# Experts, projections and a delta-rule recurrence by quarters of the sequences, with two changes to matmuls in other stages

### What does this kernel compute?

```python
x = x + L0_attn(ln(x)) ; x = x + L0_ffn(ln(x))
x = x + L1_attn(ln(x))            # 16 heads of 8, causal softmax: ctx = probs @ v
# L1_ffn: 8 experts and a shared one, all computed for all tokens (gates are zero where not chosen)
gate = top_k over all (expert, token) scores          # one global choice over all 8192 tokens
out  = sum_e gate[e] * (gelu(xf @ W1[e] + b1[e]) @ W2[e] + b2[e]) + shared
# L2_attn: per sequence, 16 heads, 8x8 state Sm, 256 steps
def step(Sm, (qi, ki, vi, bi)):
    Sk = Sm . ki ;  Sm = Sm + bi * outer(ki, vi - Sk) ;  oi = Sm . qi
h = hidden + o @ Wo ;  h = h + silu(y @ Wg) * (y @ Wu) @ Wd
x = x + L2_ffn(ln(x)) ; x = x + L3_attn(ln(x))
# L3_ffn: 16 experts of width 64, in pairs; y = einsum(h, w2, comb)
```

### What was edited?

`l1_ffn` and `l2_attention` become one function. The routing stays as it was. Then, for each quarter of the tokens (4 chunks, 8 sequences), a stage runs the nine experts over the quarter and another the projections. The recurrence of a quarter is a `DeltaRule` whose VectorE instructions stand between those of the next quarter's expert stage, four blocks to an expert; that of the last quarter stands between those of the first six pairs of chunks of the output part. A block is two time steps: cross terms of the two are worked out ahead (`prepare`), and one block is four dependent VectorE instructions, which give the outputs too. GpSimd adds each expert's result to `x`. In `l1_attention` two heads' context products are issued in turn, on 64 columns each of TensorE's array; in `l3_ffn` the gate spread takes one fp32r product over 64 rows that hold the gates' high part and their rest, which VectorE writes.

```diff
-def l2_recurrence(nc, k, scratch, beta_dram, H, HD, BG, BL):
-    ...
+def l1_ffn_l2_attention(nc, k, w1_dram, w2_dram, x):
+            ...
+            l1f_route(nc, k, w1_dram, x, w, w1_high, w1_rest, n_all, gates)
+            for part in range(PARTS):                     # 4
+                l1f_experts(nc, k, x, w, w1_high, w1_rest, n_all, gates, scratch, part)
+                l2_project(nc, k, x, cuts, n_all, scratch, H, HD, EPS, part)
+        ...
+        ahead = (PARTS - 1) * TRIPS // PARTS              # 6
+        l2_output(nc, k, x, cuts, n_all, scratch, FT, EPS, 0, ahead, PARTS - 1)
+        l2_output(nc, k, x, cuts, n_all, scratch, FT, EPS, ahead, TRIPS, None)
+
+class DeltaRule:
+    H, HD, BG = 16, 8, 8
+    BLOCKS = S // 2                                       # 128
+    RING, GROUP = 8, 4
+    GROUPS, PRE = BLOCKS // GROUP, 4
+    SLOTS = PRE + GROUPS                                  # 36
+    ...
+    def block(self, dve, b):
+        nc, HD = self.nc, self.HD
+        t, slot, cur = slice(2 * b, 2 * b + 2), b % self.RING, b % 2
+        terms, prod = self.terms[:, cur, :, :, :], self.ring[:, 2 * slot:2 * slot + 2, :, :]
+        dve.wait_ge(self.state_ready, b + 1)
+        nc.vector.tensor_tensor(prod.rearrange("p t (a v) k -> p (t a) v k", a=2)[:, :, :, 0:HD], bcast(terms[:, 0, :, :], 1, 4),
+                                bcast(self.mq[:, :, t, :].rearrange("p d t a -> p (t a) d"), 2, HD),
+                                ALU.mult).then_inc(self.products_ready, 1)
+        dve.wait_ge(self.products_ready, b + 1)
+        dve.wait_ge(self.placed, b // self.GROUP + 1)
+        nc.vector.tensor_reduce(self.ur[:, :, t].rearrange("p v t -> p t v"), prod, AX.X,
+                                ALU.add).then_inc(self.errors_ready, 1)
+        dve.wait_ge(self.errors_ready, b + 1)
+        errors = bcast(self.ur[:, 0:HD, t].rearrange("p v t -> p t v"), 3, HD)
+        keys = bcast(self.kk[:, :, t].rearrange("p d t -> p t d"), 2, HD)
+        nc.vector.tensor_tensor(terms[:, 1:3, :, :], errors, keys, ALU.mult).then_inc(self.outer_ready, 1)
+        dve.wait_ge(self.outer_ready, b + 1)
+        nc.vector.tensor_reduce(self.terms[:, 1 - cur, 0, :, :].rearrange("p v k -> p (v k)"),
+                                terms.rearrange("p s v k -> p (v k) s"), AX.X, ALU.add).then_inc(self.state_ready, 1)
+
+    def advance(self, dve, slot):
+        if slot < self.PRE:
+            self.prepare(dve, slot)
+            return
+        for b in range((slot - self.PRE) * self.GROUP, (slot - self.PRE + 1) * self.GROUP):
+            self.block(dve, b)
 ... l1f_experts, VectorE
+                for c in range(CH):                       # 4
+                    for e in range(EX):                   # 9
+                        n, m = c * EX + e, c * E + e
+                        if rule:
+                            rule.advance(dve, n)
+                        if e == E // 2 and c + 1 < CH:
+                            split(c + 1)
+                        dve.wait_ge(y_ready, n + 1)
+                        if n >= 2:
+                            dve.wait_ge(summed, n - 1)
+                        if e < E:
+                            dve.wait_ge(gs_ready, m + 1)
+                            op = nc.vector.scalar_tensor_tensor(wy[:, n % 2, :], bank[4 + n % 2][:, :], b2[:, e:e + 1],
+                                                                gs[:, m % 2, :], ALU.add, ALU.mult)
 ... l1f_experts, TensorE
+                        if n + 1 < CH * EX:
+                            inner(n + 1)
+                        if n >= 2:
+                            pe.wait_ge(wy_ready, n - 1)
+                        pe.wait_ge(hg_ready, (n + 1) * FT)
+                        for j in range(FT):
+                            mm = nc.tensor.matmul(bank[4 + n % 2][:, :], w2[:, e, j, :], hg[:, n % 2, j, :],
+                                                  start=j == 0, stop=j == FT - 1)
 ... l1_attention, context (the second pair of products, over 128 queries, likewise)
-                        nc.tensor.matmul(bank[6 + half][:, b * S:(b + 1) * S], vm[:, 2 * b, half, i * P:(i + 1) * P],
-                                         first, start=b == 0 and i == 0, stop=False)
+                        for half in range(2):
+                            quad = 2 * half + e
+                            ...
+                            nc.tensor.matmul(bank[6 + e][half * 2 * QUAD:(half + 1) * 2 * QUAD, b * S:(b + 1) * S],
+                                             vm[:, 2 * b, quad, i * 2 * QUAD:(i + 1) * 2 * QUAD],
+                                             probs[b][:, (g // 2) * J + j, (g % 2) * S:(g % 2 + 1) * S],
+                                             start=first, stop=False)
 ... l3_ffn
-                        nc.tensor.matmul(wts[:, :], expand[:, p, :, :].rearrange("e a i -> e (a i)"),
-                                         combT[s][:, :], start=True, stop=True).then_inc(inner_ready, 1)
+                        nc.tensor.matmul(wts[:, :], expand[0:2 * REST, p, :, :].rearrange("e a i -> e (a i)").bitcast(FP32R),
+                                         combT[s][0:2 * REST, :].bitcast(FP32R), start=True, stop=True).then_inc(inner_ready, 1)
```

More of the change, by code:

```diff
@@ L988, in chunk @@
                     ch.wait(ch.mark(nc.vector.reciprocal(rsum[:, :], rsum[:, :])))
-                    lo, hi = slice(0, P // 2), slice(P // 2, P)
-                    nc.vector.tensor_tensor(rsum[lo, :], bank[6][lo, :], rsum[lo, :], ALU.mult)
-                    ch.wait(ch.mark(nc.vector.tensor_tensor(rsum[hi, :], bank[7][hi, :], rsum[hi, :], ALU.mult)))
+                    for quad in range(QUADS):
+                        rows = quad_rows(quad)
+                        op = nc.vector.tensor_tensor(rsum[rows, :], bank[6 + quad % 2][rows, :], rsum[rows, :], ALU.mult)
+                    ch.wait(ch.mark(op))
                     xs = chunk_at(x, c)
@@ L1119, in chunk @@
                     scores(1, range(6))
-                    for n in range(SEQ * H):
-                        b, h = divmod(n, H)
-                        if h == 0:
+                    for n in range(SEQ * H // 2):
+                        b, m = divmod(n, H // 2)
+                        if m == 0:
                             pe.wait_ge(masked, c * ALL + (b + 1) * UNITS)
                         if not last and n in FRONT_AT:
-                            if n == 3:
+                            if n == 1:
@@ new lines, in chunk @@
+                        for half in range(2):
+                            quad = 2 * half + e
+                            h = quad * PER + i
+                            g, j = h // J, h % J
+                            mm = nc.tensor.matmul(bank[6 + e][half * 2 * QUAD:(half + 1) * 2 * QUAD, b * S + P:(b + 1) * S],
+                                                  vm[:, 2 * b + 1, quad, i * 2 * QUAD:(i + 1) * 2 * QUAD],
+                                                  probs[b][:, 8 + (g // 4) * J + j, (g % 4) * P:(g % 4 + 1) * P],
+                                                  start=False, stop=final)
@@ L1162, in l1_ffn @@
     with Stage(nc, "l1f") as st:
[L1163 to L1180, removed]
+        w1_raw = st.sbuf("w1_raw", [P, EX * F])
+        w1 = w1_raw[:, :].rearrange("p (e f) -> p e f", e=EX)
+        w_gate = w[:, 0:E]
         streams = range(ST)
@@ L1277, in _ @@
                 nc.scalar.activation(ex[:, :, :], lg[:, :, :], ACT.Exp).then_inc(exp_ready, 1)
[L1278 to L1292, removed]
             @block.vector
             def _(dve):
-                for one_ahead in (logits_read, wy_ready, done):
-                    dve.sem_inc(one_ahead, 1)
+                dve.sem_inc(logits_read, 1)
                 with dve.Fori(0, NCH // ST) as trip:
@@ L1376, in chunk @@
[L1376 to L1383, removed]
-                        dve.wait_ge(y_ready, c * EX + e + 2)
-                        if e >= 2:
-                            dve.wait_ge(acc_ready, c * (EX - 1) + e)
-                        else:
-                            dve.wait_ge(done, c + 1)
-                        if e < E:
-                            dve.wait_ge(gs_ready, c * E + e + 1)
-                            op = nc.vector.scalar_tensor_tensor(wy[:, e % 2, :], bank[4 + e % 2][:, :], b2[:, e:e + 1],
-                                                                gs[:, e % 2, :], ALU.add, ALU.mult)
-                        else:
-                            op = nc.vector.tensor_scalar(wy[:, e % 2, :], bank[4 + e % 2][:, :], b2[:, e:e + 1], None, ALU.add)
-                        op.then_inc(wy_ready, 1)
-                    dve.wait_ge(acc_ready, (c + 1) * (EX - 1) + 1)
-                    xs = chunk_at(x, c)
-                    nc.vector.tensor_tensor(xs, xs, acc[:, :], ALU.add).then_inc(done, 1)
@@ L1400, in _ @@
-                dve.wait_ge(loaded, 16)
-                split(0)
-                with dve.Fori(0, NCH - 1) as trip:
```

(134 more changed lines are left out.)

744 lines of the change are left out of this document (349 added, 395 removed).

### What does the profiler show before the change?

The page is one execution under the profiler, slowest core; times in us unless marked ns, Lnnn a source line. Parts: engine busy times, 40 slices in busy tenths (PEclk is TensorE's granted clock), DMA queues, the critical chain, the costliest instruction groups (busy, mean ns, idle before and its releaser), DMA issues. The chain is left out here.

```text
span 6694.7 us, 74855 instructions
## 1 busy us (share of the span) xinstructions
PE 5272.0 (79%) x22780; PEld 3153.9 (47%) x22780; DVE 3467.3 (52%) x7115; ACT 2390.6 (36%) x3915; POOL 1389.5 (21%) x1995
## 2 busy tenths in 40 slices
PE   7988889879999997699999860000387999997998
PEld 4444445546656565466666640000144555554554
DVE  5565656554444444311111369999534444445665
ACT  4555556414444442244554320000023444442221
POOL 2222222222121212011111115555302000000000
PEclk8988989879999996799999765555697999998999
DMA  1000000000000000000000030000100000000000
GB/s 45 1 1 1 1 1 1 2 3 0 0 0 0 0 0 29 0 0 0 0 0 0 33 130 0 0 0 0 38 13 10 0 0 0 0 0 11 0 0 25
DMA packets 16328, 57.58 MB, mean 9 GB/s; under 512 B 2128, under 2 KB 2384, under 8 KB 15184
## 3 DMA queue, kind: packets, MB, share of 16 engines
q1 hardware_dynamic: 16208, 56.11, 2.2%
HBM read 34.61 MB, written 21.50 MB: 8 GB/s over the span
## 5 line engine op out<-in xcount | busy, mean ns | idle before, releaser
L1951 PE MATMUL l2o_ps<-l2o_o,l2a_w 128*128 128x512 f32 x32 | 17.6, 678 | 831.8 <-DMA l2o_o<-l2a_o_scratch 817.4
L1467 PE MATMUL l1f_ps<-l1f_w_hg,l1f_w 128*128 128x512 f32 x1152 | 517.4, 592 | 0.0
L1391 DVE SCALAR_TENSOR_TENSOR l1f_wy<-l1f_ps,l1f_w,l1f_gs 128x512 f32<-128x512 f32 x128 | 96.1, 751 | 679.9 <-PE l1f_ps L1467 679.9
L1286 ACT ACTIVATE l1f_w_hg<-l1f_ps,l1f_w 128x512 f32<-128x512 f32 x576 | 384.9, 693 | 74.2 <-PE l1f_ps L1467 62.2
L1951 PEld LDWEIGHTS l2o_ps<-l2o_o,l2a_w 128*128 128x128 f32 x32 | 5.9, 206 | 842.2 <-DMA l2o_o<-l2a_o_scratch 818.2
L517 POOL TENSOR_TENSOR l0a_ga<-l0a_ga,l0a_y 128x512 f32<-128x512 f32 x128 | 169.2, 1322 | 797.7 <-ACT l0a_ga L430 660.3
L1467 PEld LDWEIGHTS l1f_ps<-l1f_w_hg,l1f_w 128*128 128x128 f32 x1152 | 218.1, 189 | 218.3 <-issue 207.3
L1131 PE MATMUL l1a_ps<-l1a_probs,l1a_vm 128*128 128x256 f32 x1024 | 309.1, 384 | 0.0
L1813 ACT ACTIVATE l2r_prod<-l2r_v 128x128 f32 (+1 forms) x64 | 27.9, 438 | 761.7 <-DVE l2r_states L1803 696.3
L970 DVE TENSOR_REDUCE l1a_mx<-l1a_ps 128x2 f32<-128x512 f32 (+1 forms) x384 | 232.3, 679 | 91.4 <-PE l1a_ps L1073 91.4
L2414 PE MATMUL l3a_ps<-l3a_qe,l3a_key 128*128 128x512 f32 x512 | 264.8, 599 | 16.5 <-ACT l3a_negT L2238 16.5
(11 more groups left out here) (506 smaller groups left out, 12524.5 us busy)
## 6 DMA issues: line engine op xcount, KB each, us to landing
x<-in_x SPq DMA_DIRECT2D x1, 4096.0 KB, 12.2
l2a_v_scratch<-l2p_v SPq DMA_DIRECT2D x16, 256.0 KB, 2.0
l2a_q_scratch<-l2p_q SPq DMA_DIRECT2D x16, 256.0 KB, 2.3
l2a_k_scratch<-l2p_k SPq DMA_DIRECT2D x16, 256.0 KB, 2.6
l2r_k<-l2a_k_scratch SPq DMA_DIRECT2D x8, 512.0 KB, 8.1
l2r_v<-l2a_v_scratch SPq DMA_DIRECT2D x8, 512.0 KB, 13.4
l2r_q<-l2a_q_scratch SPq DMA_DIRECT2D x8, 512.0 KB, 15.6
l2a_o_scratch<-l2r_q SPq DMA_DIRECT2D x8, 512.0 KB, 4.9
```

What stands on the lines that cost most here:

```text
L1286: nc.scalar.activation(hg[:, e % 2, j, :], bank[j][:, :], ACT.Gelu_apprx_tanh, bias=b1[:, e, j:j + 1]).then_inc(hg_ready, 1)
L1467: mm = nc.tensor.matmul(bank[4 + e % 2][:, :], w2[:, e, j, :], hg[:, e % 2, j, :], start=j == 0, stop=j == FT - 1)
```

### How fast was the old version?

| | us |
|---|---|
| median of 3 runs | 6688.23 |
| lowest, highest | 6688.15, 6695.67 |
| profiled execution's own time | 6696.64 |
| its span | 6694.7 |
| `l1_attention`, scores and context, from first to last | 1487 to 2560 |
| experts of `l1_ffn` with their gate products and sums | about 2767 to 3722 |
| projections of `l2_attention` | 3724 to 3973 |
| recurrence (its loop 4014 to 4764) | 3973 to 4780 |
| output part | 4780 to 5032 |
| `l3_ffn` | 6100 to 6680 |

### What happened to the run time?

Faster: a run takes 4.6% less time than it did.

| | before | after |
|---|---|---|
| median of 3 runs, us | 6688.23 | 6383.28 |
| lowest, highest | 6688.15, 6695.67 | 6383.12, 6386.19 |
| ratio of the times, 95% interval | | 0.9542 [0.952, 0.9564] |
| span of the profiled execution | 6694.7 | 6384.3 |

The kernel is 305 us faster. 6170 us was forecast, from 5980 to 6330: the direction is right, the time lies outside the range, and three fifths of the forecast gain (518 us) came.

A forecast was written before the change was run, and what follows sets the result against it. Before, TensorE bound the experts and VectorE the recurrence; after, VectorE would bound three expert quarters. 6688 less 330 (recurrence moved), 120 (context) and 55 (last stage) gave 6183 us; 6170 us was predicted, range 5980 to 6330.

The forecast's parts named there:

- the output part: Stage after the projections: 340 us for its first part with the last quarter's recurrence beside it, 63 us for its second.
- the new bound and its price: Expert stages: four blocks of 1.9 us make an expert 9.2 us, no longer 6.62, with VectorE the bound in three quarters.
- GpSimd's add: Experts with recurrence beside them: GpSimd's sum slows VectorE, adding 0.8 us to each expert.
- the context: First attention, 512 heads at 0.65 us: two column halves at once save 168 us, of which 120 us were counted.
- the waits: First attention's context: the next chunk's interleaved norm chain shows as waits, so 120 us of 168 were counted.
- the last stage: Gate spread: one fp32r product of 0.23 us for 0.86 us, 80 us in 128 pairs, 55 us left by VectorE's chain.
- projections and experts: Projections 258 us; first expert quarter 240 us, each of the other three 331 us.
- separate 40 us: Loads, stores and barriers of the rebuilt experts, projections, recurrence and output stages, counted as one term of 40 us.
- the preparation: Work ahead of the blocks in each of three expert quarters: 37 us beside 32 experts of 9.2 us.

### Why was the prediction wrong?

**The main cause.** The recurrence no longer has a stage of its own, in which TensorE was idle for 800 us; its VectorE work stands beside the experts and the output part. With the same blocks in stages of their own the kernel took 7053 us, against 6383 beside the experts and 6688 before, so the overlap is the gain. It gives 241 us and not the stage's 807, because VectorE then sets the length of what it stands beside: three expert quarters of 343 us and not 245, and an output part of 477 and not 258. With half of the blocks left out, an expert fell back to 6.67 us, TensorE's own time, and the kernel took 6020 us.

**Right: the new bound and its price.** The prediction made a block 1.9 us and an expert with four blocks 9.2 us, bound by VectorE. A block takes 1.94 us where nothing runs beside it, and an expert 8.89 us. It charged 0.8 us for GpSimd's add; that costs 0.48 us: with the add cut to one column, experts took 8.41 us and the kernel 6336. The Trainium skill, "SBUF — State Buffer", section "Who interferes with whom", says that a VectorE instruction with two SBUF inputs contends with a GpSimd instruction that reads SBUF, and that reductions do not contend. The trace agrees: under the add, the outer product, with two SBUF inputs, goes from 0.39 us, its length in the other blocks, to 0.88 and ends 0.25 us behind the add, and the reduction ahead of it stays at 0.46. The product ahead of that reduction has two SBUF inputs as well; it began 0.17 us before the add and kept its 0.60 us.

**Wrong: the output part, 74 us.** The sum had 340 us for the part with the recurrence beside it and 63 us for the rest, and measured were 415 + 62. The work was not sized too small: VectorE is busy for 329 of the 415 us. The sum added VectorE's own work and the blocks, as if the two filled each other's gaps, and left no room for the 86 us in which VectorE stands idle. VectorE takes its instructions in order. One trip of two chunks after, with the blocks' rows left out, shows where it stands before a product of TensorE with no block ahead of the wait:

```profile
4511.20 1.40 DVE L1978 SCALAR_TENSOR_TENSOR l2o_y<-l2o_h,l2o_w,l2o_ps 128x512 f32<-128x512 f32 x2
4516.98 0.69 DVE L1987 TENSOR_TENSOR l2o_sg<-l2o_sg,l2o_ps 128x512 f32<-128x512 f32 x1 [4.39 <-PE l2o_ps L2030]
...
4545.78 0.69 DVE L1990 TENSOR_TENSOR l2o_h<-l2o_h,l2o_ps 128x512 f32<-128x512 f32 x1 [0.62 <-PE l2o_ps L2035]
4549.22 0.69 DVE L1990 TENSOR_TENSOR l2o_h<-l2o_h,l2o_ps 128x512 f32<-128x512 f32 x1 [2.75 <-PE l2o_ps L2035]
```

With the second stream's 0.17 us that is 7.9 us of this 64.6 us trip. In the whole part VectorE waits 26.5 us at the first of these places (`L1987 <- PE L2030`) and 20.2 us at the second (`L1990 <- PE L2035`). The other idle times are 11.5 us for the input product (at the first trip, and at the end for the trips behind this part), 6.4 us for the load of the keys, 2.9 us for ScalarE's copies and some 17 us in gaps of under 0.15 us between instructions. With the groups of blocks moved in front of such waits a trip took 61.4 us, and the stretch from experts to `l2_ffn` fell by 22 us.

Part of the first wait is TensorE's clock, which the sum did not have. The granted clock was 0.73 in the 415 us, where the output part before had 0.91. In the trip shown it was 0.50 from 4492.5 to 4516.0, with TensorE at work for 9.7 of these 23.5 us, and the four products that VectorE waits for took longer than in the kernel with the recurrence in stages of its own, where the clock was 1.00 at the same place. TensorE here, then TensorE and VectorE there:

```profile
4511.99 3.78 PE L2024 MATMUL l2o_ps<-l2o_y,l2o_w 128*128 128x512 f32 x4 [4.83 <-DVE l2o_y L1978]
```

```profile
5208.47 2.10 PE L2046 MATMUL l2o_ps<-l2o_y,l2o_w 128*128 128x512 f32 x4
...
5211.54 0.69 DVE L2009 TENSOR_TENSOR l2o_sg<-l2o_sg,l2o_ps 128x512 f32<-128x512 f32 x1 [2.15 <-PE l2o_ps L2052]
```

The wait is 2.15 us there and 4.39 here, and 3.7 to 4.6 in the six trips: some 12 us of the 74 are the clock, an estimate from these rows that no run has tried.

**Wrong: the context, 72 us.** The prediction gave 120 us of a possible 168 to two heads at once; 48 came. TensorE's timeline around one step of the next chunk's norm, after:

```profile
1722.94 0.39 PE L1152 MATMUL l1a_ps<-l1a_probs,l1a_vm 128*64 128x128 f32 x4
1723.45 1.05 PE L143 MATMUL l1a_ps<-mean_matrix,l1a_sq 128*128 128x1 f32 x8
1724.43 0.65 PE L1144 MATMUL l1a_ps<-l1a_probs,l1a_vm 128*64 128x256 f32 x4
...
1727.82 0.60 PE L1144 MATMUL l1a_ps<-l1a_probs,l1a_vm 128*64 128x256 f32 x4
...
1728.47 0.60 PE L1144 MATMUL l1a_ps<-l1a_probs,l1a_vm 128*64 128x256 f32 x4
```

and before:

```profile
1734.26 0.38 PE L1133 MATMUL l1a_ps<-l1a_probs,l1a_vm 128*128 128x128 f32 x2
1734.48 0.95 PE L143 MATMUL l1a_ps<-mean_matrix,l1a_sq 128*128 128x1 f32 x8
1735.29 0.68 PE L1131 MATMUL l1a_ps<-l1a_probs,l1a_vm 128*128 128x256 f32 x2
```

The price of the products was right: two heads take 0.65 us (1727.82 to 1728.47), as one did. The last chunk, which has no steps of a next chunk between its products, shows nearly the whole saving: from the division ahead of it to its own it was 59.4 us before (2502.22 to 2561.58) and is 49.6 after (2460.85 to 2510.43), 9.8 us less where 168 us in 16 chunks make 10.5. The 14 stretches ahead of it fell by 2.7 us each. Three things were mis-sized or missed.

First, the waits, which the prediction named and put at 3 us a chunk. A chunk's context held VectorE's chain for the next chunk in its shadow. Before, TensorE waited 2.6 us in all in front of the keys' products (`L1052 <- DVE l1a_kpart`) and not at all in front of the two other steps. Of its waits after, in total us, times, longest, these three are new or grown, 69 us more together:

```profile
PE l1a_ps L1062 <- DVE l1a_kpart L968: 36.8, 15, 2.5
...
PE l1a_ps L1044 <- DVE l1a_rmsx L957: 23.4, 15, 1.6
...
PE l1a_ps L136 <- ACT l1a_probs L914: 11.7, 15, 0.8
```

With three of the steps placed earlier the second of them went from 23.4 to 3.9 us, and the stage lost 16 us.

Second, the clock. Behind the longest wait TensorE's granted clock was 0.76 for 5.9 us of the chunk, where that part had 1.00 before, and the 24 products of the keys took 6.6 us and not 5.2. The chunk before had its own time at half the clock further on, so not all of this is new: between the first and the last division the clock was at half for 75 of 1004 us before and for 99 of 957 after (means 0.96 and 0.95). Its part is at most 12 us, half of the difference, an estimate.

Third, the change between products on 64 and on 128 columns. From the last product ahead of the norm step to the first behind it, it is 1.49 us after (1722.94 to 1724.43) and 1.03 before (1734.26 to 1735.29); the chunk's six such steps take 0.23 to 0.46 us more each (medians, waits taken out), 27 us over 14 chunks and some 29 over 15, not tried by a run. The Trainium skill, "TensorEngine Tiling (Array Packing)", section "Key Properties", says that different tiles can work in parallel and that a change of the tiling mode drains TensorE; the trace agrees with the first, by 0.65 us for two heads, and the longer steps fit the second. With 69 and 12 us of waits and clock that is 110 of the 120 us that the products saved and the kernel did not.

**Wrong: the last stage, 31 us.** The prediction gave 55 us of 80; 24 came. It blamed VectorE's chain ahead of time, but TensorE waited 40.6 us for it where it had waited 41.9. The mis-sized term is the product's price. A step in TensorE's timeline before, then after:

```profile
6395.38 0.39 PE L213 MATMUL l3f_inner<-l3f_n_high,l3f_w_rest 128*128 128x512 f32 x1
6395.61 1.02 PE L2693 MATMUL l3f_inner<-l3f_combT,l3f_expand 128*128 128x512 f32 x2
6396.47 1.02 PE L2708 MATMUL l3f_out_ps<-l3f_hid,l3f_w 128*128 128x512 f32 x2
6396.93 0.80 PE L211 MATMUL l3f_inner<-l3f_n_high,l3f_w_high 128*128 128x512 f32 x1
```

```profile
6127.44 0.40 PE L213 MATMUL l3f_inner<-l3f_n_high,l3f_w_rest 128*128 128x512 f32 x1
6127.77 0.50 PE L2754 MATMUL l3f_inner<-l3f_combT,l3f_expand 64*128 64x512 f32 x1
6128.20 1.13 PE L2769 MATMUL l3f_out_ps<-l3f_hid,l3f_w 128*128 128x512 f32 x2
6128.76 0.80 PE L211 MATMUL l3f_inner<-l3f_n_high,l3f_w_high 128*128 128x512 f32 x1
```

The spread goes from 0.86 to 0.43 us, not to 0.23, and the starts ahead of it and behind its successor move apart by 0.10 us each. From `L213` to `L211` it is 1.55 us before and 1.32 after: 0.23 us a pair and not 0.63, 29 us for 128 pairs. The product on 64 rows stands between products on 128 rows; that the change of shape is the reason fits the rule of the Trainium skill quoted above, and no run has tried it. TensorE's granted clock is a small part: from the second to the last chunk's centring it was 1.00 before and 0.97 after, at half in nine short stretches; a trip of two chunks with one such stretch takes 66.6 to 66.9 us and one with none 66.7, and the trip with the longest, 6.8 us, takes 68.7, so about 2 us. With the old matmuls in this stage and in the context, the kernel took 6455 us, 72 more than after: both together are worth 72 us where 175 were forecast.

**Wrong: projections and experts, 28 us.** Four stages of projections took 285 us and not 258, because each of three more fills and drains its pipeline between barriers (70 us a quarter, 62.75 as one stage). An expert quarter took 343 and not 331 us: the preparation with its loads 50, 32 experts of 8.89 us, and 8.5 us of store and barrier, which the sum had in a separate 40 us. 245 + 3 x 343 + 285 are 1559 us where the sum had 240 + 993 + 258, with that 40 besides 1531; 28 us more. (The sum set all this against 2265 us of before, where the same cuts give 2277; that hides 12 us of the misses.)

The misses are 74, 72, 31 and 28 us, all to one side, 205 us; 6183 + 205 = 6388 us, against 6383 measured. The range held the miss of one term, not of four, and the two large ones have for the most part one root: an overlap was booked as if freed time were also used.

### What carries over to other kernels?

When work moves beside another stage, work out for each engine the row of its instructions between two of its waits, and take the longest; as long as that row stays below the other engine's time the added work is free (two blocks in an expert cost nothing), and what goes beyond it is paid (with four the row is 8.89 us, 2.3 us more than TensorE's 6.62). A gain on an engine that was full shrinks by every chain that ran in its shadow: list these chains with their lengths before halving the shadow. An in-order engine fills only the waits that its added work stands in front of; and a product of another shape between others is priced by its neighbours' starts, not by its columns.

### What was not expected of the hardware?

- A GpSimd add of 512 columns (two SBUF inputs) lasts 1.29 us in the experts before and 1.59 us on average after, where the recurrence's VectorE work stands beside it in three of the four quarters: both sides lose.
- A VectorE reduction of 1024 elements in groups of 8 with a stride between them takes 1.87 to 2.00 us. A product of 1024 elements in SBUF takes 1.23 us with its elements side by side or every second one, and 1.95 to 2.03 us where one operand takes every fourth element of `mq`, which holds two values interleaved. The preparation with these takes 38.8 us with nothing beside it and was put at 37.
- Two halves of TensorE's columns ran float32 products of different heads fully at once (0.65 us for a pair), but a full-width step between such products, with a passage to it and one back, took 0.23 to 0.46 us more than before, and a single 64-row product that was put at 0.23 us took 0.43 us, and the starts around it moved apart by 0.20 us more.
